# A fused attention and mixture-of-experts kernel: the last batch is routed earlier, and the list of routed tiles holds 79 tiles

### What is the reference?

```python
hidden = cond_attention(x, cond_512).reshape(-1, 256)       # 8192 tokens
logits = hidden @ router_w.T                                # 16 experts
top_vals, top_idx = jax.lax.top_k(logits, 1)
scores = sigmoid(scattered(top_vals, top_idx))              # 0 for experts that were not picked
routed_in = hidden[None, :, :] * scores.T[:, :, None]
gate, up = split(einsum('nth,nhf->ntf', routed_in, gate_up_proj), 2)
routed_out = einsum('ntf,nfh->nth', up * silu(gate), down_proj)
shared = silu(hidden @ shared_gate_w.T) * (hidden @ shared_up_w.T) @ shared_down_w.T
return x + (shared + routed_out.sum(axis=0)).reshape(x.shape)
```

### Which lines change?

The list of tiles is one shorter (79 for 80), since 8192 tokens over 16 experts never need more than 79 tiles of 128; the last body of the unrolled loops of all engines has nine tiles for ten. In the period of batch 30, `turn`, `out_linear` and `route_in` of batch 31 each come one or two groups earlier, and VectorE does `highest` and `choose` of batch 31 after group 5. TensorE ranks batch 31 after `shared_in` of group 7, before the last two `shared_out`. VectorE places batch 31 and makes the first step of the list at the end of that period, ahead of `y_low`, instead of in the next period after the last group. The scatter of the token numbers of batch 30 waits for groups 2 and 3 instead of 4 and 6. In the period of batch 31 `count_tiles` comes first, `turn_starts` after two `shared_in`, and the ten-step part of the list (now `list_tiles(2)`) after the last group of batch 30, with the copy of the list (now `list_tiles(3)`) after group 1 instead of group 3.

```diff
 G = SF // F
 JG = JT // G
 NMOD = 6
-ROUTED = TOKENS // P + EXPERTS
+ROUTED = TOKENS // P + EXPERTS - 1
 LEAD = 7
 SPLITS = 4
 UNROLL = 10
+BODIES = ROUTED // UNROLL
+REST = ROUTED - BODIES * UNROLL
 TABLE = EXPERTS * TOKENS + ROUTED * P
 EMPTY = TOKENS
 EXPERTS_IN = 16 * 2 * BATCH
...
             for n in range(SPLITS):
                 weight_low(n)
-            def scatter_ids(f, paced=True):
+            def scatter_ids(f, paced=True, early=False):
                 wait(pool, "slot_ready", f + 1)
                 for t in range(TILES):
                     if paced:
-                        wait(pool, "hid_ready", JT * f + 5 + 2 * t)
+                        wait(pool, "hid_ready", JT * f + (3 + t if early else 5 + 2 * t))
                     pool.indirect_dma_start(slot_table[:, :], bass.IndirectOffsetOnAxis(slot[:, t:t + 1], 0),
                                             tokid[:, t:t + 1], None, bounds_check=TABLE - 1, oob_is_err=False)\
                         .then_inc(sem("slots_out"), 16)
-            with pool.Fori(0, BATCH - 1) as f:
+            with pool.Fori(0, BATCH - 2) as f:
                 scatter_ids(f)
+            scatter_ids(BATCH - 2, early=True)
             scatter_ids(BATCH - 1, paced=False)
             def gather(g, u):
...
                     last = nc.tensor.transpose(bank[0][:, k * P:(k + 1) * P], gat[:, 0, k * P:(k + 1) * P], ident)
                 last.then_inc(sem("rx_done"), 1)
-            def period(b, after=True, attend_on=True, gram_on=True, project_on=True, next_rank=False, listing=False):
+            def period(b, after=True, attend_on=True, gram_on=True, project_on=True, early=False, listing=False):
                 n, m = b + 1, b + 2
+                if listing:
+                    count_tiles()
                 shared_in(b, 0)
                 shared_in(b, 1)
+                if listing:
+                    turn_starts()
                 if after:
                     shared_out(b - 1, 7)
-                if listing:
-                    count_tiles()
                 if attend_on:
                     attend(n, 0)
                 shared_in(b, 2)
...
                 shared_in(b, 3)
                 if gram_on:
                     gram(m, 0)
+                if early:
+                    turn(n)
                 shared_out(b, 1)
-                if listing:
-                    turn_starts()
                 shared_in(b, 4)
                 if gram_on:
                     gram(m, 1)
-                if attend_on:
+                if attend_on and not early:
                     turn(n)
+                if early:
+                    out_linear(n)
                 shared_out(b, 2)
                 shared_in(b, 5)
-                if attend_on:
+                if attend_on and not early:
                     out_linear(n)
+                if early:
+                    route_in(n)
                 shared_out(b, 3)
                 shared_in(b, 6)
-                if attend_on:
+                if attend_on and not early:
                     route_in(n)
                 shared_out(b, 4)
                 shared_in(b, 7)
+                if early:
+                    route_rank(b + 1)
                 if listing:
                     first_rows()
                 shared_out(b, 5)
                 if project_on:
                     project(m + 1)
                 shared_out(b, 6)
-                if next_rank:
-                    route_rank(b + 1)
             project(0)
             gram(0, 0)
...
             with pe.Fori(1, BATCH - 3) as b:
                 period(b)
             period(BATCH - 3, project_on=False)
-            period(BATCH - 2, gram_on=False, project_on=False, next_rank=True)
+            period(BATCH - 2, gram_on=False, project_on=False, early=True)
             period(BATCH - 1, attend_on=False, gram_on=False, project_on=False, listing=True)
             shared_out(BATCH - 1, 7)
             pe.wait_ge(sem("ys_ready"), NT)
...
                 act.sem_inc(sem("weights_passed"), 1)
                 nc.scalar.activation(gu_hi[:, u % 2, :], weights, ACT.Copy).then_inc(sem("gu_hi_ready"), 1)
-            def period(b, after=True, attend_on=True, gram_on=True, routed_next=False):
+            def period(b, after=True, attend_on=True, gram_on=True, early=False, routed_next=False):
                 n, m = b + 1, b + 2
                 if after:
...
                 silus(b, 2)
                 hid_high(b, 2)
                 silus(b, 3)
+                if early:
+                    aT_copy(n)
                 hid_high(b, 3)
                 silus(b, 4)
-                if attend_on:
+                if early:
+                    yT_copy(n)
+                if attend_on and not early:
                     aT_copy(n)
                 hid_high(b, 4)
                 silus(b, 5)
-                if attend_on:
+                if attend_on and not early:
                     yT_copy(n)
                 hid_high(b, 5)
                 if gram_on:
...
             with act.Fori(1, BATCH - 3) as b:
                 period(b)
             period(BATCH - 3)
-            period(BATCH - 2, gram_on=False)
+            period(BATCH - 2, gram_on=False, early=True)
             period(BATCH - 1, attend_on=False, gram_on=False, routed_next=True)
             silus(BATCH - 1, 7)
             hid_high(BATCH - 1, 7)
...
                 v.tensor_tensor(gu_lo[:, u % 2, :], weights, gu_hi[:, u % 2, :].bitcast(F32), ALU.subtract)\
                     .then_inc(sem("gu_lo_ready"), 1)
-            def period(b, after=True, attend_on=True, gram_on=True, project_on=True, listing=False):
+            def period(b, after=True, attend_on=True, gram_on=True, project_on=True, early=False, listing=False):
                 n, m = b + 1, b + 2
                 if attend_on:
                     soft_scale(n)
...
                 if after:
                     hid_low(b - 1, 7)
                 if listing:
-                    next_ids(b)
-                    place(b)
-                    list_tiles(1)
+                    list_tiles(2)
                 if gram_on and after:
                     keys(m)
                 hidden(b, 0)
...
                 if attend_on:
                     mod_out(n)
                 if listing:
-                    list_tiles(2)
+                    list_tiles(3)
                 else:
                     if not isinstance(b, int) or b > 0:
                         next_ids(b)
...
                 hidden(b, 2)
                 if attend_on:
                     values_turn(n, 0)
+                if early:
+                    values_turn(n, 1)
                 hid_low(b, 2)
                 hidden(b, 3)
-                if attend_on:
+                if attend_on and not early:
                     values_turn(n, 1)
                 if gram_on:
                     values(m)
-                if listing:
-                    list_tiles(3)
                 hid_low(b, 3)
                 hidden(b, 4)
                 if gram_on:
...
                 if project_on:
                     keys_next(m + 1)
                 hid_low(b, 5)
+                if early:
+                    highest(n)
+                    choose(n)
                 hidden(b, 6)
                 if listing:
                     dve.wait_ge(sem("expert_in"), EXPERTS_IN)
                     gu_low(0, 0, gate_up_of(dve, 0))
                 hid_low(b, 6)
-                if attend_on:
+                if early:
+                    next_ids(n)
+                    place(n)
+                    list_tiles(1)
+                    y_low(n)
+                elif attend_on:
                     highest(n)
                     choose(n)
                     y_low(n)
...
             with dve.Fori(1, BATCH - 3) as b:
                 period(b)
             period(BATCH - 3, project_on=False)
-            period(BATCH - 2, gram_on=False, project_on=False)
+            period(BATCH - 2, gram_on=False, project_on=False, early=True)
             period(BATCH - 1, attend_on=False, gram_on=False, project_on=False, listing=True)
             hidden(BATCH - 1, 7)
             hid_low(BATCH - 1, 7)
...
+            with pe.Fori(1, BODIES) as g:
                 for u in range(UNROLL):
                     routed(g, u, False, False)
-            for u in range(UNROLL):
-                routed(ROUTED // UNROLL - 1, u, False, True)
+            for u in range(REST):
+                routed(BODIES, u, False, True)
...
```

More of the change, by code:

```diff
@@ L333, in _ @@
                 load_slots(0, u)
-            with sp.Fori(1, ROUTED // UNROLL) as g:
+            with sp.Fori(1, BODIES) as g:
                 for u in range(UNROLL):
                     load_slots(g, u)
+            for u in range(REST):
+                load_slots(BODIES, u)
         @block.gpsimd
@@ L397, in scatter @@
                     .then_inc(sem(f"res_out{u}"), 16)
-            last = ROUTED // UNROLL - 1
+            last = BODIES
```

(38 more changed lines are left out.)

### What did one profiled run look like?

How to read it: one execution, slowest core, us unless ns; L and a number is a source line. 1 busy time by engine, 2 the same in 40 slices (tenths; PEclk the granted TensorE clock), 3 DMA queues, 4 the chain that set the end, 5 groups by cost and what they waited for, 6 DMA issues and landing times.

```text
span 1165.9 us, 49496 instructions
## 1 busy us (share of the span) xinstructions
PE 1113.3 (95%) x19065; PEld 1032.0 (89%) x19066; DVE 870.4 (75%) x2157; ACT 555.1 (48%) x1266; POOL 260.0 (22%) x251
## 2 busy tenths in 40 slices
PE   4789999999999999999999999999999789999996
PEld 2689999999999999999999999999999778888884
DVE  4467777777777777777777777777776678888884
ACT  1444444444444444444444444444444457766663
POOL 0500000000000000010000000000001377777775
PEclk9899999999999999999999999999999999999998
DMA  6022222322222222222223222222112234454451
GB/s 195 20 57 66 63 63 74 72 77 65 82 67 63 63 63 65 65 63 63 63 63 82 74 69 79 70 63 63 63 52 65 76 112 130 139 148 137 140 138 41
DMA packets 81102, 93.62 MB, mean 80 GB/s; under 512 B 21756, under 2 KB 64928, under 8 KB 81060
## 3 DMA queue, kind: packets, MB, share of 16 engines
q1 hardware_dynamic: 68660, 63.63, 18.8%
q0 software_dynamic: 12400, 29.42, 8.5%
HBM read 58.82 MB, written 36.29 MB: 82 GB/s over the span
## 4 chain that ended last, share of the span: by engine, by line
PE 86%; DMA 4%; issue 3%; DVE 2%; POOL 2%; SPq 1%; ACT 0%; POOLq 0%; DVEq 0%; ACTq 0%
PE bank L562 30%; PE bank L573 16%; PE bank L477 7%; PE bank L691 6%; PE bank L495 6%; PE bank L463 5%; PE bank L517 5%; PE bank L704 4%; PE bank L530 3%; PE bank L509 2%; POOL sb_arena L378 1%; DMA out_rows<-sb_res,sb_idx 1%; DMA slot_table<-sb_tokid,sb_slot 1%; PE bank L679 1%; DMA sb_idx<-slot_table 1%
## 5 line engine op out<-in xcount | busy, mean ns | idle before, releaser
L562 PE MATMUL bank<-sb_y_hi,sb_gu_hi_w 128*128 128x256 f32 x1024 | 291.1, 284 | 2.9 <-DVE sb_y_lo L1065 1.4
L562 PE MATMUL bank<-sb_y_lo,sb_gu_hi_w 128*128 128x256 f32 x1024 | 288.3, 282 | 0.4 <-issue 0.4
L562 PE MATMUL bank<-sb_y_hi,sb_gu_lo_w 128*128 128x256 f32 x1024 | 287.9, 281 | 0.0
L367 POOL DMA_INDIRECT slot_table<-sb_tokid,sb_slot x64 | 62.3, 973 | 802.8 <-DVE sb_hid L1074 765.0
L814 ACT ACTIVATE sb_hid_hi<-sb_hid 128x256 fp32r<-128x256 f32 x256 | 106.2, 415 | 276.2 <-DVE sb_hid L1074 217.4
L562 PEld LDWEIGHTS bank<-sb_y_hi,sb_gu_hi_w 128*128 128x128 f32 x1024 | 193.3, 189 | 6.6 <-DVE sb_hid L1074 1.7
L562 PEld LDWEIGHTS bank<-sb_y_hi,sb_gu_lo_w 128*128 128x128 f32 x1024 | 193.1, 189 | 0.5 <-issue 0.5
L562 PEld LDWEIGHTS bank<-sb_y_lo,sb_gu_hi_w 128*128 128x128 f32 x1024 | 193.1, 189 | 0.0
L1070 DVE SCALAR_TENSOR_TENSOR sb_silu<-sb_silu,bank 128x256 f32<-128x256 f32 x256 | 106.2, 415 | 110.5 <-ACT sb_silu L808 110.4
L573 PE MATMUL bank<-sb_down_hi,sb_hid_hi 128*128 128x256 f32 x512 | 167.4, 327 | 1.0 <-DVE sb_base L1145 0.7
L1080 DVE TENSOR_TENSOR sb_hid_lo<-sb_hid,sb_hid_hi 128x256 fp32r<-128x256 f32 x256 | 105.7, 413 | 62.5 <-ACT sb_hid_hi L814 59.4
(11 more groups left out here) (140 smaller groups left out, 2093.0 us busy)
## 6 DMA issues: line engine op xcount, KB each, us to landing
sb_arena<-in_xT SPq DMA_DIRECT2D x32, 256.0 KB, 2.8
routed_rows<-sb_ys SPq DMA_DIRECT2D x32, 256.0 KB
y_rows<-sb_ys SPq DMA_DIRECT2D x32, 256.0 KB
sb_base<-in_x SPq DMA_DIRECT2D x32, 256.0 KB, 2.7
sb_e_gu<-in_gate_up SPq DMA_DIRECT2D x32, 256.0 KB, 2.8
routed_rows<-sb_base SPq DMA_DIRECT2D x32, 256.0 KB, 2.2
sb_e_down<-in_down SPq DMA_DIRECT2D x32, 128.0 KB, 2.9
sb_arena<-demod_rows SPq DMA_DIRECT2D x31, 128.0 KB, 2.9
```

Of the source, the lines that this page charges most:

```text
L562: last = mm(ps_gu[j % 2][:, h * F:(h + 1) * F], w[:, j // JG, k, lo:lo + P], a[:, k, :], start=(k == 0 and n == 0), stop=(k == KT - 1 and ...
```

### How long did it take before?

| | us |
|---|---|
| median of 3 runs | 1172.69 |
| lowest and highest | 1168.09, 1174.61 |
| the profiled execution | 1167.73 |
| its span in the trace | 1165.9 |
| PE (TensorE) busy | 1113.3 (95%) |
| DVE (VectorE) busy | 870.4 (75%) |
| ACT (ScalarE) busy | 555.1 (48%) |
| POOL (GpSimd) busy | 260.0 (22%) |

### What was expected?

The prediction took TensorE to bound the kernel, standing still only for single waits. The front's 1.7 us and the tile's 2.7 us sum to 4.4 us, from 1172.7 to 1168.3 us, range 1163.5 to 1172.5 us.

### Faster or slower?

New time over old: 0.9952, so close to no change.

The changed kernel took 1167.66 us (median of 12 runs) and the kernel before 1172.88 us in the same comparison; the ratio is 0.9952, 95% interval 0.9929 to 0.9975, or 5.6 us faster (2.9 to 8.3). In a second comparison the ratio was 0.998, interval 0.9945 to 1.0015. Some executions of either kernel are disturbed and over 1.5% slower than the fastest one (the ratios leave them out, the medians don't), and since the first profiled execution of the changed kernel was one of them (span 1181.6 us), the rows of after come from a second one (its own time 1166.18 us, its span 1164.4 us).

A forecast was written before the change was run, and what follows sets the result against it.

The forecast's parts named there:

- The term of the tile: In the list of routed tiles: leaving one out saves a full TensorE step, 2.70 us, plus a GpSimd gather and scatter.
- The front: Before the first routed rows: hiding TensorE's 2.7 us gather wait, less about 1 us of cost, gives 1.7 us.
- the same shift: At batch 31's sum: placing some 4 us earlier brings the base load earlier too; its 1.14 us wait isn't counted twice.
- The chain from placing to gather: Before tile 0's gather: batch 31's token numbers are placed, scattered and read back as slots; placing comes some 4 us earlier.
- The new stalls: On VectorE: placing and listing ahead of `y_low` costs 0.8 us, ten list steps before the transposes about 1 us.
- The strongest way to slower: Transposes and list steps before VectorE's hidden parts stall TensorE at four or five groups, over 10 us: 1179 us; slower 0.06.

### Why was the prediction right in its time and wrong in one of its two terms?

**The main cause of the gain is the tile left out.** The forecast priced it at a full step of TensorE, 2.70 us. Ten more empty tiles in the list made the changed kernel 26.9 us slower (1194.04 for 1167.11 us), 2.69 us for each, and the 79-tile list alone, with the old order at the front, had a ratio of 0.9965 (0.9931 to 0.9998) to the kernel before. In the same comparison the new order at the front alone, with 80 tiles, had 1.0001 (0.9968 to 1.0033), and the whole change 0.998 (0.9945 to 1.0015), no faster than the shorter list alone. The term of the tile was right. It is about half of the 5.6 us that were measured, and nearly all of the lower end of their interval (2.9 to 8.3).

**The front was mis-sized as against the trace that it was read from.** The forecast took a wait of 2.7 us of TensorE for tile 0's gather as the gain to be had, less about 1 us of new stalls: 1.7 us (its terms, 0.8 + 1 - 0.6, make 1.2 us of cost and so 1.5 us). Times here are counted from one instruction that all traces have, the first matmul of the second group of batch 30, called the mark. The wait did go: it is 0.5 us in the changed kernel, and not for the gather, and the transpose of tile 0's rows behind it came 41.3 us after the mark for 43.2 us, 1.9 us earlier. But the sum that ends the first stage came 46.1 us after the mark for 46.4 us, only 0.3 us earlier. The step that failed is the one from "the longest wait of TensorE" to "the time that its removal gives": it put nothing down for what TensorE would wait for next. Behind that wait stood a second chain, nearly as late. In the changed kernel it reads so (timeline of ScalarE, then of VectorE):

```profile
918.95 1.06 ACT L831 ACTIVATE sb_gu_hi_w<-sb_e_gu 128x1024 fp32r x1 [0.59 <-PE bank L567]
919.91 0.36 ACT L819 ACTIVATE sb_silu<-bank 128x256 f32<-128x256 f32 x1
...
921.82 1.23 DVE L1203 TENSOR_TENSOR sb_gu_lo_w<-sb_e_gu,sb_gu_hi_w 128x1024 fp32r<-128x1024 f32 x1 [0.63 <-issue]
922.96 0.42 DVE L1095 TENSOR_TENSOR sb_hid_lo<-sb_hid,sb_hid_hi 128x256 fp32r<-128x256 f32 x1
```

The row of the same `hid_lo` in the kernel before:

```profile
924.49 0.42 DVE L1080 TENSOR_TENSOR sb_hid_lo<-sb_hid,sb_hid_hi 128x256 fp32r<-128x256 f32 x1
```

ScalarE splits the first expert's weights (1.06 us) ahead of the tanh of group 6, and VectorE its half (1.23 us, after 0.63 us of issue) ahead of that group's `hid_lo` (the low part of its hidden values, which the next product needs). This `hid_lo` starts 922.96 - 880.02 = 42.9 us after the mark, for 924.49 - 881.92 = 42.6 us before: the chain did not move ahead with the routing. TensorE, no longer held by the gather, waits 1.7 us for `hid_lo` instead of 0.3 us, and so loses most of its 1.9 us. The load of the last `base`, which the sum adds to, was as late in the kernel before: VectorE waited 1.14 us for it. The forecast let this wait go with the same shift. The load was indeed issued 3.1 us earlier (40.4 us after the mark for 43.5 us), but VectorE waits 1.06 us at the same place, now for TensorE's last product.

Two runs bear out that the wait for the gather was not what set the end. With tile 0's transposes made free of the gather and nothing else changed, the ratio to the kernel before was 1.0015 (0.9981 to 1.0049), and 1.8 us of waits for `hid_lo` stood where the 2.7 us had been. With the split of the weights moved behind the last group of the changed kernel, the sum came at 44.9 us, 1.3 us earlier, though the gather was no earlier; the split then delayed the first routed product instead, which came 47.5 us after the mark for 47.2 us.

**The chain from placing to gather gave less at each link.** The placing moved 3.6 us (the forecast said some 4). The first load of slots was issued 33.5 us after the mark (913.51 - 880.02) for 36.7 us (918.57 - 881.92), so 3.2 us earlier; the first gather 37.1 for 39.6 us, 2.5 us earlier; the sum 0.3 us. From that load to the first gather 3.6 us passed for 2.9 us. In the changed kernel the load was issued 3.7 us behind the last store of `base` (256 KB), in the kernel before 7.5 us behind it, so the store may have been in flight beside it; that this slowed the load is read from the rows and was not tested. In the other profiled execution of the changed kernel the slot load began 916.93 - 882.36 = 34.6 us after the mark, so this part moves by about 1 us between executions of one kernel.

**The new stalls were of the right kind and somewhat smaller.** The forecast gave 0.8 us for `y_low` behind the placing and about 1 us for the ten list steps; the trace shows 0.4 us and 0.6 us. The wait for the list's first step (`more`) is 0.3 us for 0.4 us, and the stall of 0.6 us on `hid` is gone, as the forecast said. Up to the transpose the cost is some 0.4 us in all, for about 1 us forecast: 2.2 us less of waiting there made it 1.9 us earlier.

**The old front varies, and the first trace of it was a good one.** In three traces of the kernel before or of one with its front unchanged, the sum came at 46.4, 48.6 and 48.9 us after the mark; in four with the new front (80 and 89 tiles and the change twice) at 46.1 to 46.4 us. Against the mean of the three, 48.0 us, the new front is 1.8 us better, close to the forecast's 1.7 us, but not by its reasoning: the later two contain spells in which TensorE ran at half its clock behind the longer gaps of the old front, of which the forecast had no word. And the new front is not rid of such spells: in three of its four traces one starts at 926, 928 and 945 us, about at the sum or behind it, where the time of the sum does not count it. Three traces are few, and the timing of the new front alone (1.0001, 0.9968 to 1.0033) neither shows nor rules out 1.7 us. How the 5.6 us divide beyond the tile's 2.7 us stays open. So does the spread of the kernel before, 1172.88, 1168.14 and 1173.62 us in three comparisons. That the forecast of 1168.3 us lies within 0.7 us of the measured 1167.66 us is in part luck: its term for the front is not borne out, and the size of the gain moved from 5.6 to 2.3 us between two comparisons.

**The strongest way to slower did not come.** No group of the two last periods shows a stall of over 1 us in the changed kernel: the earlier scatter of batch 30 had landed when VectorE asked for it (no wait stands before its step on the token numbers, for 1.06 us in the kernel before).

### What carries over to other kernels?

The longest wait of the bounding engine is an upper limit for what its removal gives directly; before it is counted, follow the operand that the next instruction needs on the other engines, and count only the distance to the second-latest. A tile that is empty for every input costs a full step (2.69 us here), so where one engine is busy through the whole list, the tightest bound on a padded list is a gain that needs no overlap argument. Where a term hangs on the landing of transfers, take it from more than one trace: the same front ended at 46.4 and at 48.9 us.

### What did the runs show of the hardware?

A gap of TensorE can cost twice. Its granted clock has the levels 1.00 and 0.50 here (2.4 and 1.2 GHz), and the windows show a fall to 0.50 behind gaps: from about 909 us in the kernel with one tile fewer, where TensorE had been busy for 0.72 of the 2 us from 906 to 908; after a wait of 1.13 us in the kernel whose tile 0 doesn't wait for its gather (six microseconds at 0.50, some 3 us lost by an estimate); and after a wait of 3.98 us in the second trace of the kernel before. A gap did not always bring it: 0.9 us for `more` passed at 1.00 in that second trace, and so did the 2.7 us wait of the first. In the first the fall came later, near 948 us, behind a wait of 2.3 us in the second stage, and in the changed kernel at 928 us (start and end, length, busy time and instructions of PE, PEld, DVE, ACT and POOL, granted clock, DMA share, GB/s):

```profile
926.00:928.00 2.00, 1.10 (x6) 0.77 (x5) 1.74 (x3) 1.48 (x2) 0.76 (x2) 0.95 0.46 128
928.00:930.00 2.00, 2.00 (x7) 1.51 (x7) 0.84 (x2) 0.46 (x2) 0.00 (x0) 0.50 0.41 127
930.00:932.00 2.00, 2.00 (x8) 1.53 (x8) 1.23 (x2) 1.32 (x3) 0.77 (x1) 0.70 0.08 5
```

Eight of the nine traces of this study show at least one such spell between 900 and 960 us. Where it lies decides whether the end of the first stage carries its cost or the second stage does.

The Trainium skill, page "TensorE: Matmul & The Clock Gate", section "Part 1: The HAM clock gate", says that the activity monitor sets one of two levels only, half or full. The traces agree: no window that lies inside a spell shows another level than 0.50. The two traces of the kernel before have their spell in different places, at 948 and at 930 to 934 us.

GpSimd's output scatters took 1047 ns each in the first trace of the kernel before (span 1165.9 us) and 1155 ns in the second (span 1177.3 us), with 5.1 us and 8.1 us of TensorE's waits for gathers in the second stage. GpSimd's gathers follow each other at 2.67 us there (949.29 and 951.96 us in the first trace), close to TensorE's 2.70 us. That a slower scatter makes TensorE wait was read from these two traces and not tried by itself, and it isn't the whole of it: in the kernel whose tile 0 doesn't wait for its gather the scatters took 1043 ns, and TensorE still waited 7.7 us for gathers.
